# Two bias loads, the places of gathered rows and two weight loads change their order at a stage boundary

## The chip, the cores and the metric

The kernel runs on the 8 cores of one Trainium2 chip. The batch of 16 sequences is split by two, so each core computes 4096 tokens of 1024 features with its own copies of the weights, and no core waits for another. The metric is the device time in microseconds of the slowest core.

## The reference

One layer has a recurrent part and a feed-forward part with four experts, joined by a gate:

```python
xn = _layernorm(x)
s  = xn + o * scan(f, i * v)      # f, o: sigmoid(rmsnorm(xn) @ W.T); f >= 0.9; v enters by its row sum over a head
e  = argmax(xn @ W_router)        # one of 4 experts for each token
h  = gelu(xn @ W1[e] + b1[e])     # 1024 -> 4096
y  = layernorm(h @ Wo + bo + xn)
out = x + s * silu(y)
```

## The kernel before

**Stage one** goes over 8 tiles of 512 tokens. For each of 64 steps `q` (8 for a tile) TensorE multiplies the tile's transposed rows `xrT[t % 4]` with two weight slices (line 713), ScalarE takes the sigmoid, and VectorE does the recurrence (lines 1124 to 1136). The result `yfm` is transposed back a tile later (`do_Y`, line 682), copied to `ytm` by ScalarE (line 963) and stored by SyncE (`store_y`, line 379). Beside this VectorE sorts the tokens by expert, which gives the row numbers `idx_s`.

**Stage two** is the first expert product, in 8 slices of the 4096 columns. It starts by gathering the normalized rows in sorted order: 35 gathers of 128 rows, 2 KB each (`gather(i)`, line 498, issued by GpSimd into the buffers `xg`). TensorE transposes each (`do_G(i)`, line 778, in two halves through two banks of PSUM that are used in turn). The first 15 gathered blocks are the small ones (`NSM` is 15), in which 128 tokens share an expert: step `k` of a loop transposes block `k + 1` and multiplies block `k` with eight weight rows (`small`, line 818). Between the eight products of a step stand the transpose of the last tile's result (`do_Y(NT - 1, k)`, for `k` under 8) and that of an earlier block's product (`do_H(k - 2)`, line 832). VectorE adds the bias to each product (`add_bias`, line 1423, tile `hs`), ScalarE takes the gelu (line 1026, tile `hb`), and VectorE copies the transposed product to `st_s` (`ev_H`, line 1436), which makes a bank of PSUM free for the next half of `do_G`. The other 20 gathered blocks form five big tiles of 512 tokens (`first`, line 804): beside the products of one big tile stand the gathers' transposes of the next. Slices 1 to 7 repeat the products with other weights. Below, G(i) and H(k) stand for these transposes.

**Stage three** is the second product (line 882), with the last layer norm, the gate and the scatter of the output.

All transfers are issued in program order on two queues: GpSimd's (weights with their change to bf16, gathers) and SyncE's (inputs, stores, the bias of a slice). Each `load_bias` is one transfer of 1 MB: the 8 KB of a slice's bias, repeated over 128 partitions. What a buffer of gathered rows waits for is set by the SBUF it lies on: the buffers lie on `xrT` tiles 0 to 2 (12), on `xrT` tile 3 (7) and on `yfm` of the last tile (4), and three of the first twelve are used again already within the 15 small blocks. `rows_buf(i)` says which buffer gather `i` takes. The weight rows of slice 1 (`load_rows(1, 6)` and `load_rows(1, 7)`) overlap no gather buffer; they wait for the sort.

Of the kernel before, what the change touches and what calls it, by code (L numbers as in the profile page):

```python
# [18 lines left out]
SUB = 4  # L19
# [3 lines left out]
E = 4  # L23
SL = 8
# [4 lines left out]
NSM = REST // 128 + E - 1  # L29
NSLOT = NBIG + NSM  # L30
NBK = SUB * NBIG + NSM
# [3 lines left out]
ES = CH * 128  # L35
# [2 lines left out]
EPS3 = 1e-12  # L38
FORGET_LB = 0.9
ROUND = 12582912.0  # L40
XA, XC, XB = 12, 7, 4
XG = XA + XC + XB
NU = 4
KB = 1024

OFF_C, OFF_W1, OFF_XT, OFF_ST, OFF_LO = 17 * KB, 31 * KB, 95 * KB, 179 * KB, 206 * KB
W1BANKS = [0, 1, 2, 7, 3, 4]
NWB = len(W1BANKS)
# [86 lines left out]

def rows_buf(i):

    if i < NSM:
        return i % XA
    n = i - NSM  # L140
    if n < XC:
        return XA + n
    if n < XC + XB:
        return XA + XC + n - XC
    if n == XC + XB:
        return XA
    if n < 4 * SUB:
        return XA + 3 + n - 3 * SUB
    return XA + XC + n - 4 * SUB


def build_core():
# [22 lines left out]
    def place(name, shape, dt, off):  # L175
        return nc.alloc_sbuf_tensor_at(name, shape, dt, offset=off)

    def cst(name, shape, dt):
# [44 lines left out]
    b1nat = place("b1nat", [128, 128], F32, OFF_W1 + 28 * KB)  # L223
    nornat = place("nornat", [KC, 128], F32, OFF_W1 + 29 * KB)
    x_buf = [place("x_a", [128, SUB * D], F32, OFF_W1 + 32 * KB), place("x_b", [128, SUB * D], F32, OFF_W1 + 48 * KB)]
    xg = ([place("xg%d" % i, [128, D], BF16, OFF_XT + 32 * KB + 2 * KB * i) for i in range(XA)]
          + [place("xg%d" % (XA + i), [128, D], BF16, OFF_XT + 56 * KB + 2 * KB * i) for i in range(XC)]
          + [place("xg%d" % (XA + XC + i), [128, D], BF16, OFF_LO + 8 * KB + 2 * KB * i) for i in range(XB)])
    oh_lo = place("oh_lo", [128, NB * 128], BF16, OFF_W1 + 56 * KB)
    wfT = place("wfT", [128, KC * D], BF16, OFF_XT)  # L230
    woT = place("woT", [128, KC * D], BF16, OFF_XT + 16 * KB)
# [41 lines left out]
    with es:  # L273
# [48 lines left out]
        def nth(n, of):  # L322

            return n // of + 1
# [30 lines left out]
        with nc.Block() as block:  # L355
# [3 lines left out]
            def _(sy):  # L359
# [15 lines left out]
                def store_y(t, h):  # L375
                    for i in (4 * h + 2, 4 * h + 3):
                        n = TR["Y", t, i]
                        sy.wait_ge(tr_F[n % 2], nth(n, 2))
                    sy.dma_start(
                        out=ysr[t * TT:(t + 1) * TT, h * TT:(h + 1) * TT].rearrange("(s p) d -> p s d", p=128),  # L380
                        in_=ytm[h][:, :].rearrange("p (s d) -> p s d", s=SUB),
                    ).then_inc(d_y[h], 16)
# [11 lines left out]
                for q in range(NT * KC):  # L394
# [6 lines left out]
                        store_y(q // KC - 1, 0)  # L401
                    if q > KC and q % KC == 0:
                        store_y(q // KC - 2, 1)
                store_y(NT - 2, 1)

                def load_bias(s):
                    sy.dma_start(
                        out=bias[:, :].rearrange("p (e i) -> p e i", e=E),
                        in_=b1[:, s * ES:(s + 1) * ES].rearrange("(o e) i -> o e i", o=1).broadcast_to([128, E, ES]),
                    ).then_inc(d_b, 16)  # L410

                last = TR["Y", NT - 2, KC - 1]
                sy.wait_ge(tr_R[last % 2], nth(last, 2))
                load_bias(0)
                store_y(NT - 1, 0)
                store_y(NT - 1, 1)

                for s in range(SL):
                    if s + 1 < SL:
                        sy.wait_ge(v_hs, NSM * (s + 1))  # L420
                        load_bias(s + 1)
                    sy.wait_ge(v_hst, NSM * (s + 1))
                    for t in range(NBIG, NT):
                        sy.dma_start(
                            out=inter[t, :, CH * s:CH * s + CH, :],
                            in_=st_s[:, :].rearrange("p (c n) -> p c n", c=CH)[:, :, (t - NBIG) * TT:(t - NBIG + 1) * TT],
                        ).then_inc(d_ss, 16)
                    if s == SL - 1:
                        for r in range(NR):
                            sy.wait_ge(d_st[r], stored(r, CH * s))  # L430
                        sy.dma_start(out=it[0][0][:, :], in_=inter[0, :, 0:16, :]).then_inc(d_it[0][0], 16)
                        free = g_small(s, NSM - 1)
                        sy.wait_ge(w_R[free % NWB], nth(free, NWB))
                        sy.dma_start(out=it[0][1][:, 0:12 * TT], in_=inter[0, :, 16:28, :]).then_inc(d_it[0][1], 16)
# [24 lines left out]
            def _(g):  # L459
# [25 lines left out]
                def gather(i):  # L485
                    if i == 0:
                        g.wait_ge(v_idx, 1)
                    before = [m for m in range(i) if rows_buf(m) == rows_buf(i)]
                    if before:
                        last = TR["G", before[-1], 1]  # L490
                        g.wait_ge(tr_R[last % 2], nth(last, 2))
                    elif i == NSM:
                        last = TR["G", 0, 1]
                        g.wait_ge(tr_R[last % 2], nth(last, 2))
                    elif i == NSM + XC:
                        last = TR["Y", NT - 1, KC - 1]
                        g.wait_ge(tr_R[last % 2], nth(last, 2))
                    g.indirect_dma_start(
                        out=xg[rows_buf(i)][:, :], out_offset=None, in_=xnr[:, :],
                        in_offset=bass.IndirectOffsetOnAxis(ap=idx_s[:, block_of(i):block_of(i) + 1], axis=0),  # L500
                    ).then_inc(d_g[rows_buf(i)], 16)

                def load_rows(s, k):
                    g.dma_start(  # L504
                        out=w1k[s % 2][k][:, :].rearrange("p (e i) -> p e i", e=E),
                        in_=w1[:, k * 128:(k + 1) * 128, s * ES:(s + 1) * ES].rearrange("e p i -> p e i"),
                    ).then_inc(d_w1[s % 2], 16)
# [6 lines left out]
                for n in range(NT * KC):  # L514
# [8 lines left out]
                    if n == NT * KC - 2:  # L523
                        gather(0)
                        gather(1)
                for i in range(2, XA):
                    gather(i)
                g.wait_ge(vl_R, VL["S", 2] + 1)
                load_rows(1, 6)
                load_rows(1, 7)  # L530
                for i in range(XA, NBK):
                    gather(i)
                for s in range(2, SL):
                    last = g_of(s - 2, CH - 1, NBIG - 1)
                    g.wait_ge(w_R[last % NWB], nth(last, NWB))
# [64 lines left out]
            def _(te):  # L600
# [240 lines left out]
                for k in range(NSM):  # L841
                    do_G(k + 1)
                    emptied_tr(TR["G", k, 1])
                    between = {}
                    if k < KC:
                        between[2] = lambda: do_Y(NT - 1, k)
                    if k >= 2:
                        between[5] = lambda: do_H(k - 2)
                    small(0, k, between)
                do_G(NSM + 1)  # L850
                do_H(NSM - 2)
# [219 lines left out]
            def _(v):  # L1071
# [341 lines left out]
                def add_bias(s, k):  # L1413
                    n, m = g_small(s, k), s * NSM + k
                    if k == 0:
                        v.wait_ge(d_b, 16 * (s + 1))
                    if m >= 2:
                        v.wait_ge(a_hb, m - 1)
                    v.wait_ge(w_R[n % NWB], nth(n, NWB))
                    at = bass.RuntimeValue.of_register_unchecked(  # L1420
                        ew[k], min_val=0, max_val=3 * ES, guaranteed_mod_val=0, out_of_modulus=1 << s)
                    r = v.to_reg(at * 4)
                    ins = v.tensor_tensor(hs[m % 2][:, :], bank[W1BANKS[n % NWB]][:, :], bias[:, bass.ds(at, ES)], OP.add)  # L1423
                    ins.then_inc(w_F[n % NWB], 1)
                    v.free_register(bass.RegisterHandle(name=ins.ins.ins[1].regref, engine=v.engine))
                    v.free_register(r)
                    v.drain().then_inc(v_hs, 1)
# [159 lines left out]
```

## Time and profile before

| | |
|---|---|
| median of 3 runs | 1429.05 us (1424.34 to 1433.02) |
| the profiled execution | 1427.99 us, span 1426.4 us on its slowest core (core 7) |
| spans of the 8 cores | 1404.0 us (core 2), 1409.5 us (core 3), the other six 1417.5 to 1426.4 us |
| TensorE busy | 1301.0 us, 91% of the span |
| VectorE, ScalarE, GpSimd busy | 52%, 41%, 30% |
| start of stage two on core 7 | about 378 us; first big product at 462.04 us; slice 1 at 511.69 us |

Times below are microseconds from the start of the span. TensorE is the busiest engine, so time is to be found where it waits. All rows are of core 7 where nothing else is said.

### The profile page before, as it was taken

The numbers are of one execution on the slowest core, as the hardware profiler recorded it, in microseconds if no ns is written. First come the engines' busy times: TensorE is split into PE (matmuls) and PEld (weight loads), VectorE is DVE, ScalarE is ACT, GpSimd is POOL, SyncE is SP. The second block draws the span as 40 slices with busy tenths as digits, with TensorE's granted clock in tenths as the row PEclk, the third lists the DMA queues.
The fourth block names the chain that finished last, engine by engine and source line by source line (L and its number), as shares of the span: only waits on it lengthen the run. The fifth ranks groups of instructions, "written<-read, shape, count | busy, mean of one in ns | idle before, by whom it ended". The sixth has DMA issues, their size and how long they took to land.

```text
span 1426.4 us, 24376 instructions; the slowest of 8 cores (1404.0 to 1426.4 us)
## 1 busy us (share of the span) xinstructions
PE 1301.0 (91%) x7228; PEld 631.3 (44%) x7228; DVE 739.8 (52%) x1120; ACT 591.6 (41%) x965; POOL 423.0 (30%) x381
## 2 busy tenths in 40 slices
PE   2869899998667899999999999999899999999995
PEld 1434445553334444445444444544344444444442
DVE  1277778778613134404032231400298877888766
ACT  4478888743344433343333333340143323333332
POOL 2001111132421110101101010003377766775662
PEclk9999999999979999999999999999999999999998
DMA  9814463179592579989798998979957467476431
GB/s 174 186 49 106 112 191 104 60 119 157 91 195 67 120 130 146 153 161 131 156 134 159 131 166 164 159 215 201 294 174 248 140 210 242 142 251 198 157 118 60
DMA packets 117303, 220.03 MB, mean 154 GB/s; under 512 B 6776, under 2 KB 80640, under 8 KB 115136
## 3 DMA queue, kind: packets, MB, share of 16 engines
q0 software_dynamic: 59360, 107.76, 40.2%
q1 hardware_dynamic: 57824, 110.70, 28.1%
q8 instruction: 72, 1.18, 0.3%
q14 instruction: 47, 0.39, 0.1%
HBM read 199.58 MB, written 67.11 MB: 187 GB/s over the span
## 4 chain that ended last, share of the span: by engine, by line
PE 78%; DMA 5%; ACT 4%; DVE 4%; issue 3%; another core or an unknown queue 2%; DVEq 2%; POOL 1%; ACTq 1%; SPq 0%; POOLq 0%
PE bank L882 27%; PE bank L804 20%; PE bank L818 14%; PE bank L713 10%; PE bank L832 2%; ACT junk L925 2%; DMA x_a<-x 2%; DMA xg<-xnr,idx_s 1%; DMA bet_rep<-bet 1%; DMA x_b<-x 1%; PE bank L778 1%; PE bank L622 1%; PE bank L671 1%; PE bank L682 1%
## 5 line engine op out<-in xcount | busy, mean ns | idle before, releaser
L804 PE MATMUL bank<-xT,w 128*128 128x512 bf16 x1280 | 284.3, 381 | 6.7 <-ACT xT L1010 6.7
L818 PE MATMUL bank<-w,xs 128*128 x960 | 232.8, 383 | 2.0 <-issue 1.0
L882 PE MATMUL bank<-wo_sb,itB 128*128 128x512 bf16 x1024 | 227.8, 381 | 5.3 <-DMA wo_sb<-wo 5.3
L882 PE MATMUL bank<-wo_sb,itA 128*128 128x512 bf16 x1024 | 225.9, 379 | 2.7 <-issue 1.9
L1423 DVE TENSOR_TENSOR hs<-bank,bias 128x512 f32<-128x512 f32 x120 | 82.9, 691 | 263.2 <-PE bank L818 236.6
L804 PEld LDWEIGHTS bank<-xT,w 128*128 x1280 | 124.4, 98 | 151.6 <-issue 9.1
L1018 ACT ACTIVATE st<-bank,b1sel 128x512 bf16<-128x512 f32 x160 | 109.9, 687 | 172.3 <-PE bank L804 170.9
L882 PEld LDWEIGHTS bank<-wo_sb,itB 128*128 128x128 bf16 x1024 | 100.4, 98 | 127.7 <-issue 8.3
L882 PEld LDWEIGHTS bank<-wo_sb,itA 128*128 128x128 bf16 x1024 | 100.1, 98 | 124.0 <-issue 3.7
L504 POOL DMA_DIRECT2D w<-w x64 | 48.0, 783 | 320.4 <-PE bank L804 320.4
L483 POOL TENSOR_SCALAR f_sb<-f_sb 128x512 f32<-128x512 f32 x64 | 49.3, 771 | 305.6 <-ACT f_sb L970 305.6
L1026 ACT ACTIVATE hb<-hs 128x512 bf16<-128x512 f32 x120 | 75.6, 630 | 147.5 <-PE bank L832 80.9
L713 PE MATMUL bank<-xrT,wfT 128*128 128x512 bf16 x512 | 126.7, 393 | 2.5 <-issue 1.5
L818 PEld LDWEIGHTS bank<-w,xs 128*128 128x128 bf16 x960 | 89.9, 99 | 87.9 <-issue 6.4
L713 PE MATMUL bank<-xrT,woT 128*128 128x512 bf16 x512 | 121.3, 381 | 1.0 <-ACT woT L946 1.0
L1063 ACT ACTIVATE gz<-zv 128x1024 bf16<-128x1024 f32 x31 | 32.8, 1057 | 202.4 <-DVEq L1509 202.4
L1477 DVE TENSOR_TENSOR yv<-bank,xnb 128x512 f32<-128x512 f32 x64 | 41.3, 686 | 123.1 <-POOL xnb L560 94.2
L1515 DVE TENSOR_TENSOR yu<-yu,gz 128x1024 bf16<-128x1024 bf16 (+1 forms) x33 | 92.3, 2798 | 8.3 <-issue 7.9
L1436 DVE COPY st_s<-bank 128x512 bf16 x120 | 51.0, 425 | 77.3 <-issue 34.6
L560 POOL TENSOR_TENSOR xnb<-xnu,bo_rep 128x1024 f32<-128x1024 bf16 x32 | 69.6, 2176 | 39.8 <-DMA xu<-x,idx_u 39.0
L713 PEld LDWEIGHTS bank<-xrT,wfT 128*128 128x128 bf16 x512 | 49.9, 101 | 59.6 <-issue 10.1
L561 POOL TENSOR_TENSOR yu<-yu,xnu 128x1024 bf16<-128x1024 bf16 x32 | 70.9, 2214 | 0.0
(204 smaller groups left out, 1447.3 us busy)
## 6 DMA issues: line engine op xcount, KB each, us to landing
w<-w POOLq DMA_DIRECT2D x64, 512.0 KB, 22.4
inter<-st SPq DMA_DIRECT2D x32, 640.0 KB, 12.7
itA<-inter SPq DMA_DIRECT2D x8, 2048.0 KB
itB<-inter SPq DMA_DIRECT2D x7, 2048.0 KB
inter<-st_s SPq DMA_DIRECT2D x24, 512.0 KB
x_a<-x SPq DMA_DIRECT2D x4, 2048.0 KB, 13.7
xnr<-xn SPq DMA_DIRECT2D x8, 1024.0 KB, 7.0
x_b<-x SPq DMA_DIRECT2D x4, 2048.0 KB, 13.8
```

Source lines behind the costliest of these rows:

```text
L483: g.tensor_scalar(f_sb[n % 4][:, :], f_sb[n % 4][:, :], 2.0, FORGET_LB, OP.min, OP.max).then_inc(g_fmax, 1)
L560: g.tensor_tensor(xnb[n % 2][:, :], xnu[b][:, :], bo_rep[:, :], OP.add).then_inc(g_xnb, 1)
L561: g.tensor_tensor(yu[b][:, :], yu[b][:, :], xnu[b][:, :], OP.add).then_inc(g_su, 1)
L713: ins = te.matmul(pj[n % 3][:, :], wT[:, k * D + c * 128:k * D + (c + 1) * 128], xrT[t % 4][:, k * TT:(k + 1) * TT], start=(k == 0), stop= ...
L804: ins = te.matmul(bank[W1BANKS[n % NWB]][:, :], w1k[s % 2][k][:, bass.ds(v, 128)], xT[j][:, k * TT:(k + 1) * TT], start=(k == 0), stop=(k ...
L818: ins = te.matmul(bank[W1BANKS[n % NWB]][:, :], xs[i][:, k * 128:(k + 1) * 128], w1k[s % 2][k][:, bass.ds(v, ES)], start=(k == 0), stop=(k ...
L882: return te.matmul(bank[2 * (u % 4) + half][:, :], it[b][c // 16][:, (c % 16) * TT + (u % 4) * 128:(c % 16) * TT + (u % 4) * 128 + 128], w ...
L1018: sc.activation(st[row(c)][:, j * TT:(j + 1) * TT], bank[W1BANKS[n % NWB]][:, :], AF.Gelu, bias=b1sel[:, j * IC + c:j * IC + c + 1]).then_ ...
L1026: sc.activation(hb[m % 3][:, :], hs[m % 2][:, :], AF.Gelu).then_inc(a_hb, 1)
L1423: ins = v.tensor_tensor(hs[m % 2][:, :], bank[W1BANKS[n % NWB]][:, :], bias[:, bass.ds(at, ES)], OP.add)
L1436: ins = v.tensor_copy(st_s[:, :].rearrange("p (c n) -> p c n", c=CH)[:, :, bass.ds(at, 128)], tr[n % 2][:, 0:TT].rearrange("p (c n) -> p c ...
L1515: v.tensor_tensor(yu[n % NU][:, at], yu[n % NU][:, at], gz[b][:, at], OP.mult)
```

## The change

Four things change.

1. The bias of slice 0 goes to a tile of its own, `bias0`, which lies on `xrT` tile 2, and SyncE issues it one store earlier: behind the first `ysr` store of tile 6, when tile 6's projections are done, and no longer behind the second one, when its last transpose is done.
2. There are still 23 buffers for gathered rows, but four of them (`XL`) move from `xrT` tile 2 to the `yfm` buffer of tile 6. `rows_buf` and the waits in `gather` follow.
3. `load_rows(1, 6)` and `load_rows(1, 7)` are issued behind 23 gathers (0 to 22) where they stood behind 12.
4. H stands one product earlier in steps with a `do_Y`, and behind the third product in the others. The bias of slice 1 waits for the transpose of gather 25, since it overwrites the `XL` buffers; before, it waited for the last `add_bias` of slice 0.

```diff
-XA, XC, XB = 12, 7, 4
-XG = XA + XC + XB
+XA, XL, XC, XB = 8, 4, 7, 4
+XG = XA + XL + XC + XB
...
+    bias0 = place("bias0", [128, E * ES], F32, OFF_XT + 48 * KB)
...
-                store_y(NT - 2, 1)
...
-                last = TR["Y", NT - 2, KC - 1]
-                sy.wait_ge(tr_R[last % 2], nth(last, 2))
+                last = PJ["o", 8 * (NT - 1) - 1]
+                sy.wait_ge(pj_R[last % 3], nth(last, 3))
                 load_bias(0)
+                store_y(NT - 2, 1)
...
-                    if s + 1 < SL:
+                    if s == 0:
+                        last = TR["G", NSM + XC + XL - 1, 1]
+                        sy.wait_ge(tr_R[last % 2], nth(last, 2))
+                        load_bias(1)
+                    elif s + 1 < SL:
...
-                for i in range(2, XA):
+                for i in range(2, NBK):
                     gather(i)
-                g.wait_ge(vl_R, VL["S", 2] + 1)
-                load_rows(1, 6)
-                load_rows(1, 7)
-                for i in range(XA, NBK):
-                    gather(i)
+                    if i == NSM + XC:
+                        g.wait_ge(vl_R, VL["S", 2] + 1)
+                        load_rows(1, 6)
+                        load_rows(1, 7)
...
-                        between[5] = lambda: do_H(k - 2)
+                        between[4 if k < KC else 2] = lambda: do_H(k - 2)
```

SyncE's queue at the end of stage one, before. `ytm` is the tile that `store_y` stores; the names in brackets are the semaphores that a row waits for.

```order
L379 DMA ysr<-ytm0_129 128x4x512 [waits tr_F0,tr_F1]
L379 DMA ysr<-ytm1_130 128x4x512 [waits tr_F0,tr_F1]
L407 DMA bias_182<-b1 128x4x512 [waits tr_R1]
L379 DMA ysr<-ytm0_129 128x4x512 [waits tr_F0]
L379 DMA ysr<-ytm1_130 128x4x512 [waits tr_F0]
L407 DMA bias_182<-b1 128x4x512 [waits v_hs]
```

The same place now.

```order
L386 DMA ysr<-ytm0_130 128x4x512 [waits tr_F0,tr_F1]
L413 DMA bias0_106<-b1 128x4x512 [waits pj_R2]
L386 DMA ysr<-ytm1_131 128x4x512 [waits tr_F0,tr_F1]
L386 DMA ysr<-ytm0_130 128x4x512 [waits tr_F0]
L386 DMA ysr<-ytm1_131 128x4x512 [waits tr_F0]
L413 DMA bias_183<-b1 128x4x512 [waits tr_R0]
```

The first bias load has moved ahead of one store, and the second has another wait. GpSimd's queue behind gather 9, before (`xg9` is buffer 9, `w1_1_6` weight row 6 of slice 1):

```order
L498 DMA xg10_93<-xnr,idx_s_62 128x1024
L498 DMA xg11_94<-xnr,idx_s_62 128x1024
L504 DMA w1_1_6_150<-w1 128x4x512 [waits vl_R]
L504 DMA w1_1_7_151<-w1 128x4x512
L498 DMA xg0_83<-xnr,idx_s_62 128x1024 [waits tr_R1]
L498 DMA xg1_84<-xnr,idx_s_62 128x1024 [waits tr_R1]
L498 DMA xg2_85<-xnr,idx_s_62 128x1024 [waits tr_R0]
L498 DMA xg12_95<-xnr,idx_s_62 128x1024 [waits tr_R1]
```

The same place now, from gather 17 on.

```order
L512 DMA xg17_100<-xnr,idx_s_62 128x1024
L512 DMA xg18_101<-xnr,idx_s_62 128x1024
L512 DMA xg8_91<-xnr,idx_s_62 128x1024 [waits tr_R1]
L518 DMA w1_1_6_151<-w1 128x4x512 [waits vl_R]
L518 DMA w1_1_7_152<-w1 128x4x512
L512 DMA xg9_92<-xnr,idx_s_62 128x1024 [waits tr_R1]
L512 DMA xg10_93<-xnr,idx_s_62 128x1024 [waits tr_R0]
```

The two weight rows have moved past eleven gathers, and the gather ahead of them now waits for the transpose of gather 8. On TensorE, the end of step 10 before (`xs_162` is the block that is multiplied, `hb` the one that H transposes):

```order
L818 MATMUL bank<-w_0_2_138,xs_162 128x512
L818 REGISTER_ALU
L818 MATMUL bank<-w_0_3_139,xs_162 128x512
L818 REGISTER_ALU
L818 MATMUL bank<-w_0_4_140,xs_162 128x512
L818 REGISTER_ALU
L818 MATMUL bank<-w_0_5_141,xs_162 128x512
L832 MATMUL bank<-ident_bf,hb_181 128x128 x4
```

The same step now.

```order
L831 MATMUL bank<-w_0_2_139,xs_163 128x512
L845 MATMUL bank<-ident_bf,hb_182 128x128 x4
L831 REGISTER_ALU
L831 MATMUL bank<-w_0_3_140,xs_163 128x512
```

H has moved three products ahead; the number of instructions is the same on every engine.

## Rows read from the trace of the kernel before

**Rows 1.** The page: the span and its cores.

```profile
span 1426.4 us, 24376 instructions; the slowest of 8 cores (1404.0 to 1426.4 us)
```

**Rows 2.** Chain of waits, start, length, what.

```profile
377.77 20.21 DMA xg<-xnr,idx_s
```

**Rows 3.** TensorE in order of time: start, length, line, operation [idle before, releaser].

```profile
379.42 0.82 PE L778 MATMUL bank<-ident_bf,xg 128*128 128x128 bf16 x8 [0.70 <-DMA xg<-xnr,idx_s]
...
398.31 1.01 PE L778 MATMUL bank<-ident_bf,xg 128*128 128x128 bf16 x8 [15.92 <-DMA xg<-xnr,idx_s]
...
402.96 1.06 PE L778 MATMUL bank<-ident_bf,xg 128*128 128x128 bf16 x8
...
411.15 0.58 PE L778 MATMUL bank<-ident_bf,xg 128*128 128x128 bf16 x4 [4.83 <-issue]
412.69 0.59 PE L778 MATMUL bank<-ident_bf,xg 128*128 128x128 bf16 x4 [0.95 <-DVE st_s L1436]
...
417.46 0.78 PE L778 MATMUL bank<-ident_bf,xg 128*128 128x128 bf16 x8
...
420.37 0.39 PE L778 MATMUL bank<-ident_bf,xg 128*128 128x128 bf16 x4
...
424.19 0.38 PE L778 MATMUL bank<-ident_bf,xg 128*128 128x128 bf16 x4 [0.17 <-DVE st_s L1436]
...
436.43 0.38 PE L778 MATMUL bank<-ident_bf,xg 128*128 128x128 bf16 x4 [2.86 <-DVE st_s L1436]
...
462.04 3.57 PE L804 MATMUL bank<-xT,w 128*128 128x512 bf16 x8 [1.23 <-ACT xT L1010]
...
480.06 0.61 PE L778 MATMUL bank<-ident_bf,xg 128*128 128x128 bf16 x8
...
502.65 0.61 PE L778 MATMUL bank<-ident_bf,xg 128*128 128x128 bf16 x8
```

**Rows 4.** Who waited for whom: us in total, times, longest.

```profile
PE bank L778 <- DVE st_s L1436: 6.6, 13, 2.9
```

**Rows 5.** GpSimd in order of time.

```profile
374.00 1.06 POOL L498 DMA_INDIRECT xg<-xnr,idx_s  x1 [0.28 <-issue]
...
389.88 0.94 POOL L498 DMA_INDIRECT xg<-xnr,idx_s  x1 [0.27 <-issue]
390.82 1.65 POOL L504 DMA_DIRECT2D w<-w  x2
```

**Rows 6.** SyncE's queue: the bias in order of time; `ytm` between 340 and 440 us.

```profile
377.86 0.45 SPq L407 DMA_DIRECT2D bias<-b  x1
...
L379 SPq DMA_DIRECT2D ysr<-ytm x4: 359/360/360, 357.9 to 429.8; - x4
```

**Rows 7.** Tile `bias`: its loads, from issue to landing.

```profile
DMA to landing us min/median/max: 16.9/22.4/26.4
```

**Rows 8.** By stretch: busy time of five engines, granted clock, DMA share, GB/s.

```profile
370.00:374.00 4.00, 4.00 (x24) 1.90 (x22) 2.95 (x6) 1.67 (x3) 0.72 (x2) 1.00 0.03 6
...
386.00:390.00 4.00, 0.00 (x0) 0.00 (x0) 0.00 (x0) 0.00 (x0) 2.96 (x4) 0.64 1.01 103
...
394.00:398.00 4.00, 0.00 (x0) 0.00 (x0) 0.69 (x1) 0.00 (x0) 1.00 (x1) 0.50 1.00 327
...
406.00:410.00 4.00, 0.32 (x2) 0.00 (x0) 0.00 (x0) 0.00 (x0) 2.84 (x3) 1.00 1.17 118
```

**Rows 9.** ScalarE and VectorE in order of time, and the instruction queue between 405 and 406 us.

```profile
410.42 0.59 ACT L963 COPY ytm<-bank 128x512 bf16<-128x512 bf16 x1 [5.14 <-remote]
412.11 0.43 DVE L1436 COPY st_s<-bank 128x512 bf16 x1 [8.00 <-remote]
...
q14 instruction: 1, 0.01, 2.7%
```

**Rows 10.** Core 2's TensorE in order of time.

```profile
389.95 1.01 PE L778 MATMUL bank<-ident_bf,xg 128*128 128x128 bf16 x8 [11.86 <-DMA xg<-xnr,idx_s]
...
442.47 1.06 PE L804 MATMUL bank<-xT,w 128*128 128x512 bf16 x2 [1.60 <-ACT xT L1010]
```

More of the change, by code:

```diff
@@ L136, in rows_buf @@
 def rows_buf(i):
+    if i < XA:
+        return i
+    if i < XA + XL:
+        return i
     if i < NSM:
-        return i % XA
+        return i - XA - XL
     n = i - NSM
     if n < XC:
+        return XA + XL + n
+    n -= XC
+    if n < XL:
         return XA + n
[L143 to L149, printed above, removed]
+    n -= XL
+    if n == 0:
+        return XA + XL + XC
+    if n < 5:
+        return XA + XL + 2 + n
+    return XA + XL + XC + (n - 4) % XB
 def build_core():
@@ L225, in build_core @@
     x_buf = [place("x_a", [128, SUB * D], F32, OFF_W1 + 32 * KB), place("x_b", [128, SUB * D], F32, OFF_W1 + 48 * KB)]
-    xg = ([place("xg%d" % i, [128, D], BF16, OFF_XT + 32 * KB + 2 * KB * i) for i in range(XA)]
-          + [place("xg%d" % (XA + i), [128, D], BF16, OFF_XT + 56 * KB + 2 * KB * i) for i in range(XC)]
-          + [place("xg%d" % (XA + XC + i), [128, D], BF16, OFF_LO + 8 * KB + 2 * KB * i) for i in range(XB)])
+    off_g = ([OFF_XT + 32 * KB + 2 * KB * i for i in range(XA)] + [OFF_LO + 2 * KB * i for i in range(XL)]
+             + [OFF_XT + 56 * KB + 2 * KB * i for i in range(XC)] + [OFF_LO + 8 * KB + 2 * KB * i for i in range(XB)])
+    xg = [place("xg%d" % i, [128, D], BF16, off_g[i]) for i in range(XG)]
+    bias0 = place("bias0", [128, E * ES], F32, OFF_XT + 48 * KB)
     oh_lo = place("oh_lo", [128, NB * 128], BF16, OFF_W1 + 56 * KB)
@@ L403, in _ @@
                         store_y(q // KC - 2, 1)
-                store_y(NT - 2, 1)
                 def load_bias(s):
                     sy.dma_start(
-                        out=bias[:, :].rearrange("p (e i) -> p e i", e=E),
+                        out=(bias if s else bias0)[:, :].rearrange("p (e i) -> p e i", e=E),
                         in_=b1[:, s * ES:(s + 1) * ES].rearrange("(o e) i -> o e i", o=1).broadcast_to([128, E, ES]),
                     ).then_inc(d_b, 16)
-                last = TR["Y", NT - 2, KC - 1]
-                sy.wait_ge(tr_R[last % 2], nth(last, 2))
+                last = PJ["o", 8 * (NT - 1) - 1]
+                sy.wait_ge(pj_R[last % 3], nth(last, 3))
                 load_bias(0)
+                store_y(NT - 2, 1)
                 store_y(NT - 1, 0)
@@ L491, in gather @@
                         g.wait_ge(tr_R[last % 2], nth(last, 2))
+                    elif i == XA:
+                        last = TR["Y", NT - 2, KC - 1]
+                        g.wait_ge(tr_R[last % 2], nth(last, 2))
                     elif i == NSM:
-                        last = TR["G", 0, 1]
-                        g.wait_ge(tr_R[last % 2], nth(last, 2))
-                    elif i == NSM + XC:
+                        last = PJ["o", NT * KC - 1]
+                        g.wait_ge(pj_R[last % 3], nth(last, 3))
+                    elif i == NSM + XC + XL:
                         last = TR["Y", NT - 1, KC - 1]
@@ L1422, in add_bias @@
                     r = v.to_reg(at * 4)
-                    ins = v.tensor_tensor(hs[m % 2][:, :], bank[W1BANKS[n % NWB]][:, :], bias[:, bass.ds(at, ES)], OP.add)
+                    ins = v.tensor_tensor(hs[m % 2][:, :], bank[W1BANKS[n % NWB]][:, :],
+                                          (bias if s else bias0)[:, bass.ds(at, ES)], OP.add)
                     ins.then_inc(w_F[n % NWB], 1)
```

## The prediction

> **What bounds the kernel now.** The page gives the span [rows 1]; the profiled execution took 1427.99 us, 1.1 us under the median of the three runs, and the sum below is made against it. TensorE is the busiest engine, so I looked with the chain of waits and TensorE's own order of time for places where it stands still near the edited lines, and all are at the start of stage two. The chain has one long piece there: the gather issued at 377.77, 20.21 us [rows 2]. TensorE shows the same: it waited 0.70 us for gather 1 and 15.92 us for gather 2 [rows 3]. It then runs slowly: from 398.31 to 402.96, 4.65 us, it does the work that takes 2.91 us later (417.46 to 420.37) [rows 3], since the granted clock had fallen to 0.50, which is 1.2 GHz, while it idled [rows 8]. Next it stops for 4.83 and 0.95 us, and then does a step slowly again, 412.69 to 417.46, 4.77 us [rows 3]. A last stop of 2.86 us stands at 436.43 [rows 3].
>
> Why gather 2 is late is seen in three views. The bias load is issued at 377.86, 0.09 us behind it [rows 6]. The DMA engines are then full but move only 103 GB/s, and once the bias has landed 327 GB/s [rows 8]: the gathers that GpSimd had issued until then come in one burst. Gather 0, issued at 374.00 [rows 5] without the bias beside it, was no wait at all: G(0) ended at 379.42 - 0.70 = 378.72. Gather 1 was issued a little over a microsecond later and had landed by 379.4 [rows 3]. So a gather alone takes some 4 us, beside the bias 20.
>
> The Trainium skill ("DMA: Bandwidth & Descriptors", Queues, rings and completion order) says that a DMA engine takes its queues in turn, a packet at a time. By this rule gather 2, a quarter of the bias in bytes, should land long ahead of it; by the sum with it the bias costs a gather a few microseconds and moving it gains little. The 20.21 us of the chain are against this.
>
> The stops at 411 and 436 have no named releaser that was late: ScalarE's `ytm` copy and VectorE's `st_s` copy wait 5.14 and 8.00 us for something "remote" at the same time, and a packet of an instruction queue lies at 405 us [rows 9], with the DMA share at 1.17 [rows 8]. I take it that two engines wait for their next instructions behind the data in the DMA engines. The Trainium skill ("Runtime: NRT & Kernel Launch", Instruction fetch mechanics) states that each sequencer fetches its instructions in blocks with its own DMA queue; the trace's packet agrees.
>
> **The change part by part.**
>
> *Bias of slice 0.* Its new place is behind `store_y(6, 0)`, which SyncE issued at 357.9 [rows 6]; its own wait (the last projection of tile 6) is over by then. So it starts near 358.3 and lands 16.9 to 26.4 us later, median 22.4 [rows 7]: 375 to 385. The DMA engines are nearly idle at 370 to 374 (share 0.03) [rows 8], so I expect the short end, 376 to 379. Gathers 0 and 1 (374.0 and 375.3) then meet its tail. TensorE is ready for G(0) near 378.1. I charge 1.5 us, with 0 and 8 as bounds (8: landing at 384.7, and the gather 1.5 us behind it).
>
> *Gather 2.* Issued at 377.8 and about 4 us on its way it lands at 381.9; TensorE is ready for it at 398.31 - 15.92 = 382.4 [rows 3]. The wait is gone: -15.9. With it goes the slow work behind it, 4.65 - 2.91 = 1.7: -1.7. The bound on the other side is the 12 us or so left if gathers run late for a reason of their own. ScalarE's table load for the first gelu was hidden in the slow stretch; +0.5.
>
> *Later gathers.* GpSimd issues one each (389.88 - 377.77) / 10 = 1.21 us [rows 2, 5], a step consumes one each 2.9 us. Gathers 12 to 14 reuse buffers 0 to 2, whose transposes are then over; before, gather 14 waited for G(2). The `XL` buffers need tile 6's last transpose, which ends near 376, before gather 8's turn at 385. Gathers 23 to 25 wait for G(9) to G(11), GpSimd stands in line for about 8 us, and nothing behind it is near its due time: they are needed some 30 us later. Price 0.
>
> *Weight rows 6 and 7 of slice 1.* They leave 390.82 [rows 5] and go behind gather 22, which waits for G(8), some 402 in the new time: issued near 404. Slice 1 starts far later, so they cost nothing themselves. Their 2 x 0.5 MB filled the DMA engines around 406 to 410 before [rows 8], where the first fetch stop lies. So I expect this stop (4.83 + 0.95) and the slow step behind it (4.77 - 2.91 = 1.9) to go, -7.7; and the second one (2.86 at 436.43, program step 9, near 408 now) to fall beside the weight rows and grow toward the 5 to 6 us of the first: +2. Bounds: both stops gone, -2.9 more; both as large as before, +5.7 and more.
>
> *H earlier.* G's second half waits for the bank that H and the `st_s` copy hold: 0.17 us in a common step [rows 3], 6.6 us in 13 waits in all [rows 4], of which 0.95 and 2.86 are the stops above. What is left is 6.6 - 3.8 = 2.8; H one or three products earlier covers it, as `hb` is ready 3 us before. I take -2 (bounds 0.17 x 8 = 1.4 and 2.8).
>
> *Bias of slice 1 and gather 34.* G(25) began at 480.06 and G(34) at 502.65 [rows 3], 18.0 and 40.6 us behind the first big product at 462.04. With that one near 438, the bias goes at 456.6, gather 34 (it waits for G(26), 2.2 us behind) at 459, and is needed at 478.6: 19.6 us, against the 20.21 us that gather 2 took beside a bias. Cost 0 to 2; I take 0. The `st_s` stores of slice 0 go behind this bias, at about the program place where they were, and slice 1's `add_bias` is 30 us away.
>
> Sum: -15.9 - 1.7 + 0.5 + 1.5 - 7.7 + 2.0 - 2.0 = -23.3 us. From 1427.99 that is 1404.7; the median of runs is 1 us higher, so I say 1405. A second way gives the same. Core 2 shows no such stop of TensorE, and needs 442.47 - 389.95 = 52.5 us from G(2) to the first big product [rows 10], where core 7 needs 462.04 - 398.31 = 63.7 [rows 3]. With G(2) at 384, and 52.5 less 1.7 (clock) and 2 (H), plus 4.9 for the second stop, the first big product comes at 437.7, 24.3 earlier. Everything behind it is bound by TensorE or waits for what TensorE frees, and moves along. Core 2 itself gains only 11 or so, to 1393, and stays below the others.
>
> **The rivals.**
>
> *Main case (0.55):* gather wait gone, one fetch stop left: 1399 to 1411.
>
> *No fetch stop left (0.2).* If only the bias and the weight rows together cause them, thinner traffic ends both: 2.9 + 2 less, and the start of G(0) on time, 1.5: 1398 or below; down to 1394. For it: core 2 has none [rows 10]. Against: the second stop of core 7 came with no bias and no weight rows on the way.
>
> *The wait only changes its place (0.17).* The bias is still on its way until 385, gathers 0 to 2 starve behind it as gather 2 did, G(0) waits up to 8 us, and the fetch stops stay whole at 7.7 + 2.9. Gain 15.9 + 1.7 + 2 - 8 = 11.6 at the least favourable: 1405 + 12 = 1417. For it: the median landing of 22.4; against it: the idle DMA at 370.
>
> *Engines share in turn (0.05).* By a fair share, the late gather 2 has another cause than the bias, such as the burst of GpSimd's own gathers in one queue behind each other; then gather 2 is late again by up to its 15.9, and only H and part of the stops change: about 1428 - 4 = 1424, no difference. The skill's rule on turns, quoted above, is this rival's ground. Against it: G(0) and G(1) had no such wait.
>
> *Slower (0.03).* Gather 34 starves behind the bias of slice 1 and the three `st_s` stores that SyncE now issues right behind it, TensorE stops at the last big tile. It is slower than before only if the gather lands more than 23 us past its due time, 478.6, which is 43 us from issue; the longest bias landing seen is 26.4 [rows 7], so it takes a pile-up that no row shows.
>
> **How the numbers follow.** The likeliest is the main case, 1405. The range takes in the second case to 1394 and the third to 1417, with 1 to 2 us for the spread of runs: 1393 to 1419 holds a little over 8 in 10. Half a percent, 7 us, is about what a measurement of this kernel can tell from none: faster by more than that 0.91, within it 0.06, slower 0.03.
>
> **What the profile after would show.** Right: the bias issued near 358; no TensorE wait over 2 us for G(0) to G(2); granted clock at 1.0 from 382 to 402; the first big product near 438 and slice 1 near 487; G's second half without the 0.17 us waits; the weight rows near 404 and one stop of 3 to 6 us near them. Wrong: gather 0 landing past 382, a `remote` wait of 5 us or more in the last projections or in both old places, G(34) or slice 1's first products waiting for a DMA, or a gap between product and bias where there was none.

## The result, and the profile after

The changed kernel took 1421.21 us (median of 7 runs, 1417.61 to 1424.23), the kernel before, beside it, 1429.05 us. The ratio is 0.9951, with a 95% interval of 0.9931 to 0.997: half a percent faster, where 1405 us in a range of 1393 to 1419 was predicted. The prediction was wrong. Some executions of every kernel here run at a lower granted clock on one die and take longer; the ratios, and the medians by die below, leave these out.

The page, which answers to [rows 1], and the spans by core (us, then the mean granted clock):

```profile
span 1419.7 us, 24377 instructions; the slowest of 8 cores (1393.7 to 1419.7 us)
```

```profile
core 2: 1419.7 us, clock 0.977
...
core 7: 1399.8 us, clock 0.980
die 0 (median of its cores): 1415.7 us, clock 0.978
die 1 (median of its cores): 1397.0 us, clock 0.983
```

One die did about what was predicted, 1397.0 us; the other did not, and the slowest core sets the time. So the profile has to be read on a core of either die. TensorE in order of time on core 7, which answers to [rows 3] (start, length, line, operation, idle before and releaser):

```profile
378.47 0.38 PE L736 MATMUL bank<-vs_bf,sel_bf 128*128 128x512 bf16 x1
378.97 0.61 PE L791 MATMUL bank<-ident_bf,xg 128*128 128x128 bf16 x8
381.57 0.84 PE L791 MATMUL bank<-ident_bf,xg 128*128 128x128 bf16 x8 [2.00 <-DMA xg<-xnr,idx_s]
...
385.64 0.61 PE L791 MATMUL bank<-ident_bf,xg 128*128 128x128 bf16 x8
...
390.55 0.38 PE L791 MATMUL bank<-ident_bf,xg 128*128 128x128 bf16 x4 [2.01 <-ACT ytm L976]
...
436.05 2.29 PE L817 MATMUL bank<-xT,w 128*128 128x512 bf16 x5 [1.22 <-ACT xT L1023]
```

The same on core 2:

```profile
378.11 0.38 PE L736 MATMUL bank<-vs_bf,sel_bf 128*128 128x512 bf16 x1
379.51 0.61 PE L791 MATMUL bank<-ident_bf,xg 128*128 128x128 bf16 x8 [1.03 <-DMA xg<-xnr,idx_s]
...
394.36 0.58 PE L791 MATMUL bank<-ident_bf,xg 128*128 128x128 bf16 x4 [4.63 <-ACT ytm L976]
...
406.99 0.58 PE L695 MATMUL bank<-ident_bf,yfm 128*128 128x128 bf16 x4 [10.77 <-ACT xs L1023]
...
451.88 1.44 PE L817 MATMUL bank<-xT,w 128*128 128x512 bf16 x3 [1.22 <-ACT xT L1023]
```

On both the 15.92 us wait for gather 2 is gone. Core 7 reaches the first big product at 436.05, 26 us before core 7 of the kernel before (462.04). Core 2 stands still for 4.63 and 10.77 us on the way. The chain of waits of core 2, which answers to [rows 2], no longer names a gather for them. The profile writes "another core or an unknown queue", and "remote" in the rows of an engine, where it finds no releaser on the core:

```profile
374.26 5.01 DMA xg<-xnr,idx_s
...
391.15 2.41 another core or an unknown queue
394.22 11.96 another core or an unknown queue
```

As a measure for all cores I use the time from the end of the last product at L736 (the last projection) to the start of the first big product: 378.85 to 436.05 is 57.2 us on core 7, 378.49 to 451.88 is 73.4 us on core 2. Before, it was 83.8 us on core 7 and 68.5 to 84.6 over all cores. After, it is 57.2 to 58.3 on cores 4 to 7 and 73.4 to 77.8 on cores 0 to 3. What lies behind the first big product moved along on core 7, as forecast: its slice 1 starts at 485.66, and at 511.69 before.

ScalarE and VectorE of core 0, which answer to [rows 9]:

```profile
380.50 0.59 ACT L976 COPY ytm<-bank 128x512 bf16<-128x512 bf16 x1 [3.75 <-remote]
392.24 1.07 ACT L1023 COPY xs<-bank 128x512 bf16<-128x512 bf16 x2 [11.15 <-remote]
...
406.38 0.59 ACT L976 COPY ytm<-bank 128x512 bf16<-128x512 bf16 x1 [8.16 <-remote]
```

```profile
388.22 0.69 DVE L1436 TENSOR_TENSOR hs<-bank,bias 128x512 f32<-128x512 f32 x1 [11.06 <-remote]
...
406.62 0.42 DVE L1450 COPY st_s<-bank 128x512 bf16 x1 [9.99 <-remote]
```

These look like the "remote" stops of the kernel before, two or three engines at about the same time with nobody late, but on ScalarE of cores 0 to 3 they sum to 17 to 23 us from 360 to 425 us, where core 7 of the kernel before had 5.14 [rows 9]. GpSimd of core 0 stops too:

```profile
387.34 0.95 POOL L512 DMA_INDIRECT xg<-xnr,idx_s  x1 [0.30 <-issue]
392.96 0.94 POOL L512 DMA_INDIRECT xg<-xnr,idx_s  x1 [4.67 <-remote]
...
422.55 0.95 POOL L512 DMA_INDIRECT xg<-xnr,idx_s  x1 [19.87 <-PE bank L791]
423.49 1.65 POOL L518 DMA_DIRECT2D w<-w  x2
```

The last two rows answer to [rows 5]: gather 22 and the weight rows leave at 423 on core 0, near 404 by the prediction. Core 5 issues the weight rows at 404.55, core 7 at 408.97, and cores 4 to 7 show no "remote" wait of ScalarE or VectorE at all from 360 to 425 us. The stops therefore lie ahead of the weight rows, beside the run of gathers up to gather 21, which go out every 1.25 us. The same run goes out on cores 4 to 7 and stops nobody there.

The prediction took such stops for instructions that wait behind data. On core 0 the DMA queues moved this from 379 to 394 us, around the stop of ScalarE that ends at 392.24, and then from 395 to 411 us, around the one that ends at 406.38 (queue, kind: packets, MB, share):

```profile
q0 software_dynamic: 776, 2.51, 62.4%
```

```profile
q0 software_dynamic: 619, 2.01, 48.8%
```

Queue 0 is GpSimd's. No packet of an instruction queue is among them, so neither stop ended with one. The packet at 405 us in [rows 9] proves little: one of the same queue lies at 395 us on core 2 of the kernel before, and at 389 us on core 7 now, where nothing stops.

### The profile page after: what moved, and what is told of

Read it like the earlier page. It is cut to its first block, busy times and chain, and to the rows that moved or that the text cites. A ratio compares the mean times of both kernels' runs of the same rounds, so it can differ in the third digit from the quotient of the medians.

```text
span 1419.7 us, 24377 instructions; the slowest of 8 cores (1393.7 to 1419.7 us)
## 1 busy us (share of the span) xinstructions
PE 1299.3 (92%) x7228; PEld 630.3 (44%) x7228; DVE 748.0 (53%) x1120; ACT 591.1 (42%) x965; POOL 422.7 (30%) x381
## 4 chain that ended last, share of the span: by engine, by line
PE 79%; DMA 7%; ACT 4%; DVE 3%; issue 2%; another core or an unknown queue 2%; DVEq 1%; ACTq 1%; POOL 0%; SPq 0%; POOLq 0%
PE bank L895 28%; PE bank L817 20%; PE bank L831 15%; PE bank L726 10%; DMA wo_sb<-wo 3%; PE bank L845 2%; ACT junk L938 2%; DMA ysr<-ytm 1%; DMA x_b<-x 1%; PE bank L791 1%; PE bank L684 1%; PE bank L635 1%; PE bank L695 1%; DMA x_a<-x 1%
## 5 line engine op out<-in xcount | busy, mean ns | idle before, releaser
L726 PEld LDWEIGHTS bank<-xrT,wfT 128*128 128x128 bf16 x512 | 49.9, 101 | 59.5 <-issue 10.0
```

The source lines that it names most:

```text
L726: ins = te.matmul(pj[n % 3][:, :], wT[:, k * D + c * 128:k * D + (c + 1) * 128], xrT[t % 4][:, k * TT:(k + 1) * TT], start=(k == 0), stop= ...
```

## The experiments

Each kernel is the changed one with the edit shown, if nothing else is said. Each time stands beside the kernel before on the same chip, as chips differ: e1 to e3 ran on one, e5 to e8 on a second, e9 to e12 on a third, e13 to e15 on a fourth. On the second, and in e15, the granted clock of most cores is lower early in the program (0.81 from 110 to 215 us on core 0 of e15, near 1 in the changed kernel) and everything behind is some 12 us later. So times there have to be read some 12 us lower against what was expected. "To the first big product" is the measure above.

**e1.** Gathers 8 to 21 go out one a step.

```
 in gather(i), ahead of the gather:
+    if 8 <= i < 22:
+        last = TR["G", i - 6, 1]
+        g.wait_ge(tr_R[last % 2], nth(last, 2))
```

> The changed kernel, but gathers 8 to 21 each wait until TensorE has transposed the block six before, so that they are issued one per step (about 3 us) and no longer back to back (1.25 us). Theory A (the unbroken stream of gathers holds up the transfers that bring the engines their next instructions, on one die more than on the other): the common stops of ScalarE, VectorE and GpSimd after 380 us shrink from about 20 us to under 8 on cores 0 to 3, and the time falls from 1421 to 1400 to 1408. Theory B (the stops come from the tail of the bias load, which is still on its way at 376): nothing changes, 1418 to 1424. Theory C (the stops belong to the place in the instruction streams, whatever the data traffic): nothing changes either.

Measured: 1405.11 us (1403.49 to 1405.87), before 1430.94, ratio 0.9836 [0.9777, 0.9894]. The dies:

```profile
die 0 (median of its cores): 1399.7 us, clock 0.984
die 1 (median of its cores): 1401.9 us, clock 0.982
```

To the first big product 56.9 to 58.9 us on all eight cores; no "remote" wait over 2.5 us. GpSimd on core 1:

```profile
396.92 0.94 POOL L515 DMA_INDIRECT xg<-xnr,idx_s  x1 [3.08 <-PE bank L794]
400.00 0.95 POOL L515 DMA_INDIRECT xg<-xnr,idx_s  x1 [2.14 <-PE bank L794]
```

What the change gave on one die, a pace of one gather in some 3.1 us gives on both, so the unbroken stream is needed for the long stops. Gathers 0 to 7 still go out unbroken.

**e2.** The weight rows back to an early place (`if i == 11` for `if i == NSM + XC`).

> The changed kernel with the two weight rows of slice 1 back behind gather 11. Theory A: their 1 MB joins the stream of gathers near 391 us, so the stops stay or grow, also on cores 4 to 7, which have few now: 1420 to 1430, and the spans of cores 4 to 7 rise from 1397 toward 1405 or more. Theory B and C: no change, since neither the bias nor the code moves: 1418 to 1424, cores 4 to 7 near 1397.

Measured: 1420.95 us, ratio 0.9948 [0.9909, 0.9986]: no difference to the changed kernel, which had 0.9951. This chip has its stops on the other die, 1416.8 against 1397.6 us; on core 7 ScalarE and VectorE:

```profile
410.17 1.07 ACT L1023 COPY xs<-bank 128x512 bf16<-128x512 bf16 x2 [10.40 <-remote]
```

```profile
410.28 0.69 DVE L1436 TENSOR_TENSOR hs<-bank,bias 128x512 f32<-128x512 f32 x1 [21.16 <-remote]
```

The longest stop of VectorE is as long as the longest of all runs, and the die without stops (55.6 to 57.7 us to the first big product) did not get any. So the weight rows' place is not what makes these stops.

**e3.** The bias load of slice 0 back behind the last transpose of tile 6, its new buffer kept.

> The changed kernel with the bias of slice 0 issued at its old place, behind two stores and tile 6's last transpose, near 378 us, still into its own tile. All theories: gather 2 is about 12 to 16 us late again on every core. Theory A and C: the stops of the instructions stay on top or are partly hidden in that wait: 1423 to 1433, and cores 4 to 7 lose 10 us or more. Theory B: cores 0 to 3 lose their stops before 395 but gain the wait, about 1421.

Measured: 1424.37 us, ratio 0.9953 [0.9918, 0.9988]. The wait for gather 2 is back, 8.9 to 15.5 us over the cores, and behind it stops of 6 to 9 us of VectorE on cores 4 to 7. To the first big product: 66.5 to 67.4 us on cores 0 to 3, where e2, with the early bias, has 55.6 to 57.7: some 10 us are what the early bias is worth there. On the other die it is 74.2 to 77.6, like the 71.1 to 76.4 of e2: what the bias no longer costs, the stops take.

e4 had the bias on 16 of the 128 partitions and gave no result; e7 takes up its question.

**e5.** Do the stops come at a border between two blocks of instructions? 64 `drain()` more at the start of ScalarE and of VectorE move every later instruction in those streams.

> The changed kernel with 64 more drains at the start of ScalarE's and of VectorE's instructions, while both wait for the first input; everything behind stands 64 instructions later in these two streams. If the stops are a matter of where an engine's block of instructions ends, they move to other instructions of the two engines or leave the time of the gathers, and the time changes by 5 us or more either way. If the stops come from something that all engines share while the gathers stream, they stay at the same copies and additions: 1417 to 1425.

Measured: 1434.36 us, the kernel before 1440.91 us on this chip, ratio 0.9966 [0.9929, 1.0003]. Core 2, ScalarE and VectorE:

```profile
398.61 1.07 ACT L1025 COPY xs<-bank 128x512 bf16<-128x512 bf16 x2 [13.75 <-remote]
412.61 0.58 ACT L976 COPY ytm<-bank 128x512 bf16<-128x512 bf16 x1 [7.19 <-remote]
```

```profile
412.85 0.42 DVE L1454 COPY st_s<-bank 128x512 bf16 x1 [9.84 <-remote]
```

The stops stay at the same instructions as on core 0 of the changed kernel, xs, ytm and the first st_s, with similar lengths (13.75, 7.19 and 9.84 us for 11.15, 8.16 and 9.99), on one die alone. The prediction took them for fetches of instructions; of that, the part that would tie a stop to a place in the stream does not hold.

**e6.** e1 and e2 together.

> The paced kernel (gathers 8 to 21 wait for the block six before) with the weight rows of slice 1 back behind gather 11. If the stops come from full data queues of any kind, the 1 MB of weights near 392 us makes some again: 1408 to 1415. If only an unbroken stream of gathers makes them, nothing changes: 1403 to 1407.

Measured: 1420.0 us on the chip of e5, ratio 0.9835 [0.9709, 0.996]. No stop over 2.6 us up to 425 us, but on cores 0 to 3 one of 4.2 to 6.4 us on ScalarE or VectorE at 443 to 454, where six gathers leave without a pause (444.84 to 451.09 on core 0). The weight rows are not free here: TensorE waits 1.4 to 4.1 us for a gather behind them on cores 0, 3, 4 and 7, at 418 to 434, and six cores need over 61 us to the first big product (56.1 to 66.3 over all), where e1 has at most 58.9. With the 12 us of this chip taken off, the time lies at the border of the two expected ranges and decides nothing.

**e7.** e1 with a quarter of the slice-0 bias: only the columns of expert 0 are loaded (256 KB), and every `add_bias` of slice 0 takes those, whatever its expert. It shows what the bias's bytes still cost.

```
+    if s == 0:
+        sy.dma_start(out=bias0[:, 0:ES],
+            in_=b1[0:1, 0:ES].broadcast_to([128, ES])).then_inc(d_b, 16)
+        return
```

> The paced kernel with only the first expert's quarter of the bias of slice 0 loaded (256 KB for 1 MB), and that quarter added to every small block of slice 0, so the other experts' bias is left out there. If the waits for gathers 0 and 1 (0.4 to 3.3 us on each core) come from the tail of the bias load, they go: 1401 to 1403. If not, 1404 to 1406.

Measured: 1414.22 us, ratio 0.9808 [0.9691, 0.9926], against 0.9836 and 0.9835 for e1 and e6. Intervals of this width can't tell these apart. The waits for gathers 0 and 1 are still there, up to 2.1 us on six of the eight cores, so they do not come from the bias's bytes. Nor do the stops: with a quarter of the bias and paced gathers, VectorE still stops for 7.3 and 6.1 us on cores 2 and 3, at 379 to 387, beside the gathers that go out unbroken.

**e8.** The kernel before, with the pace of e1 and nothing else.

> The kernel before with nothing but the pacing of gathers 8 to 21. The wait for gather 2 beside the bias stays (11 to 16 us). The stops of 7 to 8 us at 404 to 412 us fell under the stream of gathers 12 to 21 and the weight rows: if the stream alone makes them, they go and the time is 1418 to 1423; if the bias and the weight rows make them, 1426 to 1432.

Measured: 1433.89 us, ratio 0.9944 [0.9893, 0.9996]. TensorE waits 7.8 to 14 us for gather 2 as before, the old stops at 390 to 436 are gone but for two of 4.2 and 3.5 us on core 3, and new ones came: on cores 0 to 3 of 4.7 to 7.1 us on ScalarE, at 449 to 462. Core 2, GpSimd, then ScalarE:

```profile
442.21 0.94 POOL L501 DMA_INDIRECT xg<-xnr,idx_s  x1 [2.09 <-PE bank L781]
443.46 0.95 POOL L501 DMA_INDIRECT xg<-xnr,idx_s  x1 [0.30 <-issue]
444.71 0.95 POOL L501 DMA_INDIRECT xg<-xnr,idx_s  x1 [0.30 <-issue]
```

```profile
448.83 0.58 ACT L1013 COPY xT<-bank 128x512 bf16<-128x512 bf16 x1 [6.01 <-remote]
```

The pace holds gathers back, they leave unbroken later, and the stop comes there, on the die that also stops in e5.

**e9 and e10.** e9 is e1 once more; e10 is e1 with H at its old place (`between[5]`).

> The paced kernel once more, beside the three that follow, so that they stand against it on one chip. A ratio to the kernel before of 0.983 as in its first run.

> The paced kernel with H back behind the sixth product of each step. If H's new place saves what the idle time before G's second half says (0.17 to 0.34 us in some 12 steps), it is 2 to 4 us slower than the paced kernel; if something else limits a step, the same.

Measured: 1402.54 and 1407.13 us in the profiled executions, with no ratio for either. To the first big product: 57.1 to 59.4 us in e9, 60.1 to 62.0 in e10. Who waited for whom on core 5, e10 and then e9:

```profile
PE bank L794 <- DVE st_s L1453: 3.3, 14, 0.6
```

```profile
PE bank L794 <- DVE st_s L1453: 0.9, 2, 0.6
```

H's new place is worth about 4 us (the medians over the cores, 61.7 less 57.8), twice the predicted 2. In e9 some stops of 3 to 6 us are left on cores 0 and 1, at the first steps, where gathers 0 to 7 still go out unbroken.

**e11 and e12.** The pace starts later, or earlier and closer: e11 `if 12 <= i < 22` with `i - 12`; e12 `if 5 <= i < 22` with `i - 4`.

> Pacing from gather 12 on only, each waiting for the block twelve before, so that gathers 0 to 11 go back to back (375 to 391 us) and the rest one per step. If the stops need the stream to go on past some 12 gathers, it is as fast as the paced kernel. If 12 are enough to start them, one die has stops of 5 us or more between 385 and 400, and it is 5 to 10 us slower than the paced kernel.

> Pacing from gather 5 on, each waiting for the block four before. The stops of 1 to 3 us that the paced kernel still shows on one die near 386 to 390 go, and the time is 1 to 3 us under the paced kernel, unless the shorter lead makes TensorE wait for a gather, which would make it slower.

Measured: e11 1413.32 us, ratio 0.9895 [0.9867, 0.9923]; e12 1410.62 us, 0.9863 [0.9814, 0.9912]. e11 lets about 12 gathers go unbroken, and on cores 0 to 3 it has stops again, of 4.9 to 16.3 us on VectorE, 66.1 to 71.6 us to the first big product; cores 4 to 7 have 57.4 to 58.2. e12 has 57.4 to 59.1 on all cores, so it lost its time later. On core 7 TensorE waits 6.05 us for a gather at 458.96, the price of the shorter lead; on cores 0 to 3 there are stops again. GpSimd and ScalarE of core 1:

```profile
442.39 0.95 POOL L515 DMA_INDIRECT xg<-xnr,idx_s  x1 [0.27 <-issue]
443.61 0.94 POOL L515 DMA_INDIRECT xg<-xnr,idx_s  x1 [0.27 <-issue]
444.82 0.95 POOL L515 DMA_INDIRECT xg<-xnr,idx_s  x1 [0.27 <-issue]
446.04 0.95 POOL L515 DMA_INDIRECT xg<-xnr,idx_s  x1 [0.27 <-issue]
450.89 0.94 POOL L515 DMA_INDIRECT xg<-xnr,idx_s  x1 [3.90 <-remote]
```

```profile
450.11 0.69 ACT L1034 ACTIVATE st<-bank,b1sel 128x512 bf16<-128x512 f32 x1 [6.83 <-remote]
```

The gathers held back longest run out in a row behind 436.96, and the stop (3.9 to 6.8 us on ScalarE of cores 0 to 3) is in their midst, 60 us later in the program and at other instructions. The stops move with the unbroken gathers. 6 blocks ahead is the best of the three paces.

**e13, e14 and e15.** Is it the rate of the data? e13 is e1 with plain transfers of SyncE beside gathers 7 to 18, two of 256 KB a step in rows of 2 KB, into places that nobody reads; e15 the same in steps 1 to 7 alone; e14 is e1 again. The cut shows the loop; the two stores of the last tile, which were ahead of it, stand between its steps.

```
+    for k in range(1, 13):
+        last = TR["G", k, 1]
+        sy.wait_ge(tr_R[last % 2], nth(last, 2))
+        if k > 1:
+            sy.wait_ge(d_ex, 32 * (k - 1))
+        for i in range(2):
+            sy.dma_start(out=extra[i][:, :], in_=xnr[(2 * k + i) * 128:(2 * k + i + 1) * 128, :]).then_inc(d_ex, 16)
...
```

> Paced gathers as in e1_paced, and beside gathers 7 to 18 SyncE moves two plain pieces of 256 KB each into spare places: about 512 KB more for each step of some 3 us, so that the DMA engines carry more than with 21 gathers without a pause. It leaves nothing out; the extra pieces are read by nobody. Theory A (the stream of gathers that GpSimd issues back to back starts the stops): no stops on any die, all cores 1396 to 1406 and the time 1405 plus at most 4 for gathers that land later. Theory B (any traffic at that rate on the four cores of a die starts them): stops of 5 to 12 us on the four cores of one die at 385 to 415 us, that die 10 to 18 longer than the other, time 1414 to 1424.

> The kernel of e1_paced once more, on the chip and in the call of e13, as its measure. If pacing is what took the stops away, 1402 to 1407 in undisturbed runs with the two dies within 8 us of each other; if e1_paced had luck with the die, one die is 10 to 18 longer and the time 1414 to 1421.

> As e13_paced_plain_traffic, but the extra pieces run beside steps 1 to 7 alone (14 pieces of 256 KB, some 380 to 425 us), so that ScalarE doesn't have to wait for the last of them ahead of its first gelu, which cost 18 us there. If the back-to-back stream of gathers makes the stops: stops of at most 6 us and a time of 1404 to 1412. If the rate of data makes them: one die 10 to 18 us longer and 1414 to 1422.

Measured: e13 1425.38 us, ratio 0.9976 [0.9957, 0.9995]; e15 1416.75, ratio 0.9778 [0.969, 0.9866], the lowest ratio of all, though beside 1439.75 us at best for the kernel before, which flatters it; e14 1404.37 us in the profiled execution and 1402.38 in another, with no ratio. e13's time has another cause than the stops, the wait that I gave ScalarE ahead of its first gelu for the last extra piece:

```profile
459.88 0.69 ACT L1044 ACTIVATE st<-bank,b1sel 128x512 bf16<-128x512 f32 x1 [24.32 <-DMA extra<-xnr]
```

TensorE waited 18 us for it. In e15 the pieces end earlier and ScalarE waits for none: to the first big product 56.5 to 58.4 us on all cores, one "remote" wait of 4.0 us and none longer. Its time, less the 12 us, is that of a paced kernel, and its dies are alike (1412.0 and 1412.9 us in the profiled execution). One long stretch of core 0 in e15, and then of core 0 in the changed kernel (busy time of TensorE, its weight load, VectorE, ScalarE, GpSimd; granted clock, DMA share, GB/s):

```profile
390.00:434.00 44.00, 38.23 (x286) 22.33 (x283) 18.09 (x36) 26.41 (x48) 18.16 (x19) 0.92 0.80 226
```

```profile
376.00:404.00 28.00, 10.46 (x53) 5.03 (x53) 2.40 (x5) 6.33 (x10) 17.13 (x18) 0.66 0.67 174
```

More data for longer (226 GB/s, share 0.80) makes no long stop; beside the unbroken gathers less is moved (174 GB/s, 0.67, and 178 GB/s on core 7, which does not stop) and TensorE is busy 10.46 of 28 us. So the rate of data alone is not the cause. What is left is something in the unbroken stream of gathers; which part of it, the indirect form, GpSimd's queue or the number under way, no run takes apart.

**Which die.** In the kernel before, the medians of the cores of die 0 and die 1 are 1412.5 and 1424.1 us on the chip of e1 to e3, 1421.7 and 1410.3 on that of e9 to e12, 1409.2 and 1422.5 on that of e13 and e14. Each time the longer die is the one that has the stops in e2, in e11 and e12, and the small ones in e13. Paced, both dies are alike (1400.0 and 1401.2 in e1, 1396.9 and 1396.5 in e9). So the gap of some 12 us between the dies, which the kernel before already had, goes with the stops on these three chips. It isn't strict: on the chip of e5 to e8, which has its stops on cores 0 to 3, the medians before are 1427.3 and 1423.4, with the low clock early in the program on top, and in the profiled execution of the kernel before, cores 0 and 1 have stops beside cores 4 to 7.

## Why the prediction was wrong

*The step that failed* is the part of the sum on the stops, -7.7 for the first and +2.0 for the second, and under it the reading that bias and weight rows filled the DMA engines at the first stop and so caused it. The runs put another cause in its place. The weight rows are not needed for the stops (e2), nor is the bias: on core 0 it had landed at 369.2 (353.01 and 16.2 us), ahead of the first stop, and a quarter of it left stops of up to 7.3 us (e7). Unbroken gathers are needed (e1, e8, e11, e12 took the stops away, moved them or brought them back), but not enough by themselves, since one die runs the same stream and does not stop. The stream was broken before, by gather 14, which waits for G(2). Core 7 of the kernel before:

```profile
400.07 0.95 POOL L498 DMA_INDIRECT xg<-xnr,idx_s  x1 [5.04 <-PE bank L778]
```

With gather 2 on time, gather 14 no longer pauses (on core 7 now it leaves at 394.57, 0.27 us behind the one before). And before, TensorE stood 16 us for gather 2 while gathers 5 to 13 went out; a stop of ScalarE or VectorE in that stretch would have cost nothing. After, TensorE is ready for work there, and a stop costs its length. That the wait hid stops is argued and not shown, as an engine without work shows none; for it speaks e3, where with the wait back the stopping die has stops of 6 to 9 us and not of up to 21.2, and needs as long as e2. To the first big product the 83.8 us of core 7 became 73.4 to 77.8 on the stopping die instead of 59.5 (83.8 less the 24.3 of the second way). That is 15 to 21 us above the clean die, and it is the miss of 16 us.

*What was right*, on the clean die and in e1, e9 and e14:

- The wait for gather 2 is gone (15.92 to at most 3.0 us for any of gathers 0 to 2). It is the bias: e3 brings it back alone. The rival by turns is out: beside the 1 MB broadcast TensorE waited 8.9 to 15.5 us for the gather, without it up to 3. What the queues of core 7 moved from 381 to 391 us in the kernel before, with eight gathers and a weight row issued in that time, was SyncE's alone (queue, kind: packets, MB, share):

```profile
q1 hardware_dynamic: 379, 0.78, 89.0%
```

The Trainium skill ("DMA: Bandwidth & Descriptors", Queues, rings and completion order) has a DMA engine go round its queues by the packet, which, as the prediction weighed it, would have made the delay a few microseconds. The trace does not agree here, and the measurement decides.

- The weight rows and gathers 12 to 25 cost nothing: 408.97 on core 7 for the weight rows, 5 us behind the forecast; no wait of TensorE for a weight row.
- The first big product at 431.2 to 436.1 on cores 4 to 7 (438); slice 1's first products at 485.66 on core 7 (487). Bias 1 and gather 34 cost nothing: TensorE waits 1.36 us at 478.76, for an xT copy.

*Right in size, by luck:* G(0) and G(1), forecast 1.5 us late by the bias's tail, waited 1.03 us on core 2 and 2.00 on core 7. But on core 7 the bias, issued at 357.24, had landed 16.4 us later, at 373.6, before any gather moved there, and in e7 a quarter of it left these waits as they were. What they come from is open.

*Sizes that were off*: H brought 4 us and not 2. My bound of 2.8 counted only the waits that the row of `st_s` names [rows 4]; a step is shorter by 0.2 to 0.3 us (in e9 3.04 and later 2.77, in e10 3.26 and 3.04), where the named wait is 0.17. In turn the first gelu costs TensorE 2.0 to 5.0 us on cores 4 to 7 (2.01 on core 7, 4.03 on core 5) where I had 0.5: ScalarE's `ytm` copy stands behind the table load and VectorE's first `add_bias`. The granted clock, expected at 1.0 from 382 to 402 us, was 0.83 there on core 7. The 1.21 us between gathers was divided by ten where nine lie between the two rows; neighbouring gathers are 1.21 us apart in the trace all the same.

*The chances.* Nearest to 1421 are "engines share in turn" (0.05, 1424) and "the wait only changes its place" (0.17, 1417), and neither's mechanism occurred: gather 2 was not late again, and gathers 0 to 2 did not starve. That the stops could grow far past their old size was in no case. The evidence was at hand: in the kernel before six cores show stops and cores 2 and 3 none, with the same bias and weight rows in the same places. The prediction notes this of core 2, and that the second stop of core 7 came without bias or weight rows on the way, but kept both as their cause. A cause that all cores have can't by itself explain why some don't stop.

*What stays open.* What the engines wait for in a stop is not shown: the profile calls it "remote" or an unknown queue. It strikes ScalarE, VectorE and often GpSimd within a few microseconds, in most kernels on the four cores of one die, and on each of the four chips of the experiments it is always the same die; a pace avoids the long stops, while single ones of 5 to 7.3 us remain in e7, e9, e10 and e14. Whether one core's gathers are enough, or the four of a die together make it, was not tried. Nor was how many unbroken gathers are needed: 12 were enough in e11, and e1 has seven in a row at 429 to 438 on core 1 without a stop, where e6 has a stop at such a group.

## What to carry to other kernels

A stall can hide another: when you take a wait away, price what the engines would have met in that stretch had they been running, from a core or a die that was not waiting. If cores with the same program differ by die, look for a cause that can differ by die before you blame the program's own transfers. Indirect gathers that have buffers to spare are worth trying at the pace of their consumer: here, six ahead, that was worth another 16 us, a ratio of 0.9836 against 0.9951, and four or twelve ahead were worth less.

## What the hardware showed that was not expected

- Beside 12 and more gathers of GpSimd, one each 1.21 to 1.25 us, ScalarE, VectorE and GpSimd of one die's cores stop, for up to 21.2 us at a time (e2, e5); the other die runs the same program beside it without a stop.
- Plain transfers of the same row length from SyncE beside paced gathers, 226 GB/s in sum over 44 us, bring no stop over 4 us (e15).
- A broadcast load of 1 MB issued beside the gathers makes TensorE wait 9 to 16 us for one of them; issued some 20 us earlier it lands 15.4 to 19.5 us later, about when the gathers start, and the waits for them are at most 3 us.
